# Filling the attention operand stacks inside the pipeline instead of ahead of it

## The diff under test

The seven memsets leave the first stage. They now stand in one function, `stacks()`, which POOL runs once, without any wait for other engines, right after its `x2` job of batch 0 and so ahead of its `xn_a` job of batch 0. Sizes, values and the number of memsets stay.

```diff
--- before.py
+++ after.py
@@ -595,24 +595,18 @@
             pool.tensor_tensor(ewl[:], raw_e, ewh[:].bitcast(F32), ALU.subtract).then_inc(wsplit, 1)
             pool.wait_ge(wsplit, 4)
             pool.tensor_tensor(rwl[:, :, 0:NE], raw_r, rwh[:, :, 0:NE].bitcast(F32), ALU.subtract).then_inc(wsplit, 1)
-            def key_stack(i):
-
-                pool.memset(ks[i][:].bitcast(F32), 0.0).then_inc(stacks_ready, 1)
-                pool.wait_ge(stacks_ready, 2 if i == 0 else 6)
-                pool.memset(ks[i][QROWS:P].bitcast(F32), 1.0).then_inc(stacks_ready, 1)
-                pool.wait_ge(stacks_ready, 3 if i == 0 else 7)
-
-            pool.wait_ge(a_mm, NB)
-            pool.memset(va[:], 1.0).then_inc(stacks_ready, 1)
-            pool.wait_ge(wsplit, 5)
-            pool.wait_ge(v_ready, 1)
-            key_stack(0)
-            pool.wait_ge(tern, 12)
-            for i in range(2):
-                pool.memset(qs[i][:].bitcast(F32), 1.0).then_inc(stacks_ready, 1)
-            pool.wait_ge(lagstep, L_OUT)
-            key_stack(1)
             pipeline_may_start(pool)
+
+            def stacks():
+
+                pool.memset(va[:], 1.0).then_inc(stacks_ready, 1)
+                for i in range(2):
+                    pool.memset(qs[i][:].bitcast(F32), 1.0).then_inc(stacks_ready, 1)
+                    pool.memset(ks[i][:].bitcast(F32), 0.0).then_inc(stacks_ready, 1)
+                pool.wait_ge(stacks_ready, 5)
+                for i in range(2):
+                    pool.memset(ks[i][QROWS:P].bitcast(F32), 1.0).then_inc(stacks_ready, 1)
+                pool.wait_ge(stacks_ready, 7)
 
             def rstd_of(i, b, made):
 
@@ -626,6 +620,8 @@
                     after(pool, x3_init, before(b, AT["x2"], AT["gbias"]))
                     pool.tensor_tensor(x2[:], xl[:, b.par], a0[:, b.par].unsqueeze(1).to_broadcast([P, T, D]),
                                        ALU.add).then_inc(x2_made, 1)
+                    if b.group is None and b.residue == 0:
+                        stacks()
                 if job == "xn_a":
                     after(pool, lna_var, b)
                     after(pool, xna_made, b.ago(1))
```

## What the kernel has to compute

```python
x = x + L0_xattn(layernorm(x), ctx)      # correlation over all batches, top 12 lags, softmax, weighted rolls
x = x + L0_ffn(layernorm(x))             # 8 experts, the best one per row, times its probability
x = x + L1_xattn(layernorm(x), ctx, mask)# 16 heads of 16: softmax(q k / 4, masked) v, then Wo
x = x + L1_ffn(layernorm(x))             # quantized gate, up and down products, inner 1024
```

## Where the time went without the edit

| what | value |
|---|---|
| median of 3 runs | 1902.67 us (1894.14 to 1904.59) |
| profiled execution, its own time | 1902.67 us |
| span in the profile | 1900.8 us |
| PE busy | 1615.6 us, 85% |
| DVE busy | 1215.8 us, 64% |
| ACT busy | 1094.0 us, 58% |
| POOL busy | 772.8 us, 41% |
| mean granted TensorE clock | 0.929 |

### Profiler output for the unedited kernel

The page is one execution under the profiler, slowest core; times in us unless marked ns, Lnnn a source line. Parts: engine busy times, 40 slices in busy tenths (PEclk is TensorE's granted clock), DMA queues, the critical chain, the costliest instruction groups (busy, mean ns, idle before and its releaser), DMA issues.

```text
span 1900.8 us, 34726 instructions
## 1 busy us (share of the span) xinstructions
PE 1615.6 (85%) x10422; PEld 1192.8 (63%) x10422; DVE 1215.8 (64%) x3300; ACT 1094.0 (58%) x2418; POOL 772.8 (41%) x962
## 2 busy tenths in 40 slices
PE   5945789999999899988999899888999899999764
PEld 4824556666666666666666666666766566666542
DVE  5872446666666677776677577657676666666533
ACT  1211245666666566665666566656666566666553
POOL 2364323444444344444444344434444444444221
PEclk9966789999999899998999999999999999999886
DMA  7712332333333233222323333333222222322200
GB/s 261 228 34 64 73 75 65 74 80 80 80 80 80 70 80 79 73 65 51 74 71 80 81 80 80 80 81 69 75 74 64 55 74 72 80 80 63 52 13 12
DMA packets 148988, 147.25 MB, mean 77 GB/s; under 512 B 10930, under 2 KB 147772, under 8 KB 148540
## 3 DMA queue, kind: packets, MB, share of 16 engines
q1 hardware_dynamic: 148796, 144.92, 29.5%
HBM read 99.79 MB, written 42.99 MB: 75 GB/s over the span
## 4 chain that ended last, share of the span: by engine, by line
PE 37%; issue 19%; DVE 15%; DMA 12%; POOL 8%; SPq 6%; ACT 4%; DVEq 0%; POOLq 0%; ACTq 0%
PE bank L1385 15%; DMA qs<-qsplit_d 9%; PE bank L1306 6%; PE bank L1279 4%; PE bank L1268 3%; PE bank L1253 3%; DVE hm L1088 3%; SPq L527 2%; DVE mx L1040 2%; SPq L543 2%; POOL pl L665 2%; DMA qsplit_d<-pl 2%; POOL hid L644 2%; POOL x L660 1%; DVE bn L858 1%
## 5 line engine op out<-in xcount | busy, mean ns | idle before, releaser
L790 ACT ACTIVATE pt<-bank 128x512 f32<-128x512 f32 x512 | 302.2, 590 | 261.1 <-PE bank L1253 260.9
L1040 DVE TENSOR_REDUCE mx<-bank 128x2 f32<-128x512 f32 x512 | 334.8, 683 | 81.4 <-PE bank L1306 80.3
L639 POOL TENSOR_TENSOR x<-x,et 128x256 f32<-128x256 f32 x256 | 189.9, 742 | 329.1 <-ACT et L824 328.9
L1306 PE MATMUL bank<-ks,qs 96*128 96x256 f32 x1024 | 232.1, 311 | 80.4 <-DMA qs<-qsplit_d 63.8
L1306 PEld LDWEIGHTS bank<-ks,qs 96*128 96x128 f32 x1024 | 176.1, 201 | 157.1 <-issue 67.5
L644 POOL TENSOR_TENSOR hid<-hid,t 128x256 f32<-128x256 f32 x256 | 187.1, 731 | 171.4 <-DVE t L1082 168.4
L1253 PE MATMUL bank<-qs,ks 98*128 98x256 f32 x1024 | 237.0, 314 | 13.4 <-ACT pt L790 9.0
L1253 PEld LDWEIGHTS bank<-qs,ks 98*128 98x128 f32 x1024 | 162.7, 197 | 54.8 <-ACT pt L790 25.4
L1385 PE MATMUL bank<-ewh,xah 128*128 128x512 f32 x512 | 185.1, 445 | 7.0 <-issue 7.0
L1082 DVE SCALAR_TENSOR_TENSOR t<-th,bank 128x256 f32<-128x256 f32 x256 | 107.0, 418 | 103.3 <-ACT th L836 95.7
L1385 PE MATMUL bank<-ewh,xal 128*128 128x512 f32 x512 | 170.7, 416 | 0.0
(11 more groups left out here) (184 smaller groups left out, 3169.1 us busy)
## 6 DMA issues: line engine op xcount, KB each, us to landing
ks<-ksplit_d SPq DMA_DIRECT2D x96, 256.0 KB
qs<-qsplit_d SPq DMA_DIRECT2D x96, 256.0 KB, 5.9
x<-in_x SPq DMA_DIRECT2D x32, 256.0 KB, 3.2
va<-in_ctxT SPq DMA_DIRECT2D x32, 256.0 KB, 3.0
xl<-in_x SPq DMA_DIRECT2D x32, 256.0 KB
ct<-in_ctxT SPq DMA_DIRECT2D x32, 256.0 KB, 2.8
ksplit_d<-ph SPq DMA_DIRECT2D x32, 256.0 KB, 2.2
ksplit_d<-pl SPq DMA_DIRECT2D x32, 256.0 KB, 2.5
```

The lines of the kernel that those rows point to most:

```text
L639: pool.tensor_tensor(x3[:, b.quad, t], x3[:, b.quad, t], et[:], ALU.add).then_inc(e_sum[t], 1)
L790: act.activation(pt[:, s % 4].rearrange("p a c -> p (a c)"), cbank[:, :], ACT.Exp).then_inc(ex_made[s % 4], 1)
L1040: dve.tensor_reduce(mx[:, t, 2 * p:2 * p + 2], shared[:].rearrange("p (h s) -> p h s", h=2), AX_X, ALU.max).then_inc(mx_made[t], 1)
L1306: ins = pe.matmul(shared[:, j * S:(j + 1) * S], qs[par][0:QROWS, h, t * P:(t + 1) * P], ks[par][0:QROWS, h, :], start=True, stop=True)
```

## On the chip

New time over old: 1.0076, so slower.

The change made the kernel slower: 1914.1 us (median of 8 runs, 1909.86 to 1919.61) against 1898.55 us (8 runs, 1894.14 to 1909.51; the three of the table ahead are among them). The ratio is 1.0076, with a 95% interval of 1.0048 to 1.0103; on 1898.55 us that is 14.4 us more, 9.1 to 19.6. The profiled execution took 1915.38 us, its span 1913.6 us.

What follows compares the result with a forecast made beforehand. No throughput bound where the change acts, but a chain of single instructions between engines, running through POOL. 21.5 us added less 2.6 saved makes 19 us: 1902.7 + 19 = 1921.5 us, 1911 to 1928 holding it 8 times in 10.

Steps and rivals of the forecast that it cites:

- The added time: POOL, between x2 and the reciprocal deviation of batch 0's first layer norm: seven fills, 22.9 us, start the power 21.5 us later.
- The fills had been free: First stage: fills lay in POOL's idle time, ending at 152.96 us; DMA-released x2 at 155.05 starts no earlier without them.
- The saving: First stage, DVE: passes shrink from 9.76 to 3.48 us, but PE's matmuls end at 122.1, so the chain gains 2.6 us.
- interference: First stage: three identical-shaped DVE passes took 9.76 us beside the fills, 3.48 us without; the excess goes with the fills.
- No slack: Pipeline fill: every later batch queues behind batch 0, and nothing there takes the delay back; 19 us slower in all.
- absorption: Pipeline fill: DMA-set waits absorb 13 us, the 6.3 us gained in full, ending at 1905 us; within half a per cent 0.06.

## Looking back

### Why the prediction was right

Main cause: POOL works through its list in order, and the change put seven fills between two links of the chain that starts the pipeline. From POOL's sum for batch 0 (x2) to the power of its first layer norm (the reciprocal deviation, also on POOL) it took 2.83 us before and 23.91 us after, 21.1 us more, at a place where PE, ACT and DVE had next to nothing else to do: PE worked 0.6 us between 160 and 180 us, before 17. The first stage got 2.6 us shorter in exchange. Those two terms make 18.5 us; measured were 14.4 us (9.1 to 19.6), and 19.9 us (12.9 to 26.9) when the change was timed again. With a pause behind each fill, which left DVE free (two operations of 0.5 us instead of 14.3), it was 19.1 us (11.4 to 26.9): POOL's order costs the time, not DVE's waiting for POOL.

- **The added time.** The prediction summed the fills from their old durations, 22.9 us, and set the power 21.5 us later relative to x2. The trace gave 21.1: the seven fills lay between the end of x2 and the power in 22.65 us, and of that the 1.6 us in which POOL waited for DVE before were hidden. Right, 0.4 us too high.
- **The fills had been free.** Before, the last one ended at 152.96 us and x2 waited for a DMA until 155.05. The prediction took from this that x2 would not begin earlier merely because POOL was free. After, x2 was still released by that DMA, at 153.13 us. Right.
- **The saving.** Three DVE passes over 128x2048 had taken 9.76 us beside two of the fills, against 3.48 us for three like them elsewhere. The prediction called this interference but credited only 2.6 us, since PE's matmuls, which the next step also needs, ended later than the freed passes would. Measured: 3.68 us for the passes, 3.39 us of new waiting for PE behind them, and 2.6 us less in all. With the fills kept in the first stage the passes took 9.76 us again. Whoever had credited the whole 6.3 us would have forecast too small a loss.
- **What the interference is.** Before, the three passes took 4.04, 4.61 and 1.27 us. The first two in the trace of before:

```profile
115.00 4.04 DVE L914 TENSOR_SCALAR area<-area,wscale 128x2048 f32<-128x2048 f32 x1
118.96 4.61 DVE L914 TENSOR_SCALAR area<-area,wscale 128x2048 f32<-128x2048 f32 x1
```

The first began while a fill from 114.45 to 117.96 us was under way, and ended at 119.04, 1.08 us after it. The next fill began at 118.02 and took 4.47 instead of 3.51 us, to 122.49; the second pass ended at 123.57, again 1.08 us after that fill. The last pass, alone, took 1.27. So each waited until the other's instruction was over. By the Trainium skill, page "SBUF — State Buffer", section "Who interferes with whom", VectorE in a two-port mode and GpSimd contend for one shared pair of ports: whoever issues first has it for the instruction, and the other "fully blocks". The waits in these rows agree; ports and mode themselves they do not show.
- **No slack.** The prediction expected the fill of the pipeline to absorb nothing, and named absorption as the way to end at 1905 us. With the fills run three times the power came 66.4 us later relative to x2, 63.8 with the saving, and the kernel took 64.8 us more (58.7 to 70.6). With the first stage's fills kept and the set added once it took 21.6 us more (15.7 to 27.3), for 21.1 at the head. So a late start of this link passes through to the end, as far as these intervals can tell; 8% or less of it given back would not be seen.
- **What the prediction left out.** It took every duration behind the power for unchanged. In the change that held: from x2 to the power of the second layer norm it was 21.1 us more as well, and seven pairs of expert products ran at the granted clock of 0.50 before and after. It need not hold: with the fills run three times the clock rose ahead of these products, and 2.7 of the 66.4 us had come back by the second layer norm. That the change was free of this is luck, for nothing in the prediction speaks of the clock there.
- **The absolute time.** 1921.5 us were forecast and 1914.1 measured, inside the range. Of the 7.4 us between them 4.1 are the kernel before, whose median over 8 runs is 1898.55 us and not the 1902.67 us of the first three. The other 3.3 us (4.5 by the ratio) are less than the interval on the ratio leaves open, and the second timing of the change, 19.9 us, does not repeat them.
- **The 6 us that seem to come back.** In the pair of profiles the kernel is 19.2 us behind at the first power and 12.8 us at the end. The 27 batches between the fifth and the last key read took 1380.7 us in the profiled run of before and 1372.4 in that of the change, 8.2 us less. In a second profile of the change they took 1368.5 us, with the fills run three times 1373.2, with the first stage's fills kept 1375.8, with pauses added to the change 1378.4, and with the fills one job later 1375.8, and 1380.4 with pauses. So this stretch scatters by 12 us from profile to profile, and a kernel whose head is only some microseconds late reaches the value of before. The profiled run of before was also a slow one: 1902.67 us, against medians of 1898.55 us here and of 1893.62 us (23 runs) and 1894.57 us (11 runs) in the later timings. Scatter is therefore enough to explain the 6 us; as before was profiled once only, it is not shown to be all of it. The scatter goes with the granted clock: of the 23 runs the fastest, 1886.52 us, had a mean clock of 0.938, the slowest, 1905.46 us, 0.928, and over all 23 the longer times come with the lower clocks (correlation -0.88). Which of the two follows from the other was not tested.

What stays open: with the fills one job later, behind the power, the next POOL addition comes 26.79 us after x2 instead of 18.01, which less 2.6 makes 6.2 us; by the second layer norm 4.2 of them are left, as PE had worked ahead meanwhile. Yet the kernel took 11.0 us more (6.8 to 15.0), and with pauses between the fills 7.4 (2.3 to 12.3). In the first of these the total is more than the head accounts for, and no row shows why. The fills there cost more than where they were before, and by the middle values less than in the change, though the intervals overlap.

### What to carry to other kernels

Before moving work on an engine that looks free on average, look up in its timeline what it waits for at both places: here 23 us of fills cost little in the first stage, where POOL waited for a DMA at the end, and their full length at the first link of the chain that starts a pipeline. A link on which everything behind it hangs passes its delay to the end: 64.8 us measured for 63.8 at the head. One job further on, where PE can work ahead, 8.8 us at POOL had become 6.8 at the next layer norm, though the whole kernel took 11.0 us more there (6.8 to 15.0), which the trace does not account for. Credit a removed interference only down to the next thing that its successor waits for, and compare heads of traces at a common event, since the long part scatters by 12 us between profiles.

### What the runs showed of the hardware that had not been expected

Two DVE operations of 128x2 that came in the middle of POOL's first fill behind x2 were held for 14.3 us, through that fill and four more of 3.5 us, until POOL first waited on a semaphore. This stood alike in both profiles of the change, in that with the fills run three times and in that with the first stage's fills kept and the set added. With a wait behind each fill the same operations took 0.52 and 0.45 us. The rule of the Trainium skill above has the pair of ports taken for one instruction; this hold outlasts five. POOL may have taken them anew at each boundary, ahead of the waiting DVE; the rows do not show whether it did. But with the fills one job later, also without pauses, a DVE operation of 128x256 and one of 128x2 got in at the next boundary between fills, after 1.62 and 1.77 us. What tells the two cases apart was not found. Nor are all DVE operations held: the layer norm's statistics and their aggregation began inside the same first fill of the change and took 0.75 and 0.42 us, before 0.75 and 0.41. The long hold cost nothing here, because the power behind the held operations waited for POOL's fills anyway; with that power on another engine it would be the next thing to look at. The short ones, with the fills one job later, made PE's product with the gate values 5.5 us later.
